# Attention over hashed buckets, rebuilt: maxima added in PSUM, turned scores, late division, a ring of banks

## The chip, the cores and the metric

One Trainium2 chip, eight cores. The 64 sequences are divided, eight to a core, and every core runs the same program on its own eight with no exchange between cores. A core has TensorE (PE, with its weight loads as PEld), VectorE (DVE), ScalarE (ACT), GpSimd (POOL) and SyncE, whose queue (SP) issues the transfers. Each runs its own list of instructions in order and waits on semaphores for the others. The metric is the device time of the slowest core in microseconds (us); less is better.

## What is computed

The reference, cut to what matters here:

```python
h = tower(tokens)      # embedding, then 4 layers: conv, scan h = 0.95 h + 0.05 bu, gate, norm
# attention on layernorm(h): 16 heads of 16 channels; 8 tables of 16 prototypes = 128 buckets
Q, K, V = heads(Wq), heads(Wk), heads(Wv)
projK    = einsum('bhtd,dp->bhtp', K, planes_T).reshape(Bx, H, Tx, l_tables, k_bits)
logitsK  = einsum('bhtlk,kr->bhtlr', tanh(projK) / scale, protos_T)
probsK   = softmax(logitsK, axis=-1).reshape(Bx, H, Tx, s)      # over the 16 of a table
bucket_K = einsum('bhts,bhtd->bhsd', probsK, K)
bucket_V = einsum('bhts,bhtd->bhsd', probsK, V)
scores   = einsum('bhtd,bhsd->bhts', Q, bucket_K) / sqrt(dim)
attn     = softmax(scores, axis=-1)                              # over the 128 buckets
out      = einsum('bhts,bhsd->bhtd', attn, bucket_V)
h = h + out @ Wo.T + bo
h = h + fp8_dense(layernorm(h))     # x rounded to fp8 e4m3, then 256x256, + bias
```

All numbers are float32. The tokens are 64 sequences of 128; a core holds T = 128 positions on its 128 partitions, for one sequence at a time, or for two at once where the width is 256.

## The kernel before

The tower of four layers comes first: STEPS = 16 steps, each for two sequences, on all engines. It ends at about 206 us, and the change leaves it as it is. The attention follows. It is written out by hand as bodies: `attention_body(i)` is run for i = -1 to 11 on each engine, and a body works on several sequences b at once, in stages. Body i makes the table logits of sequence i, the buckets and scores of sequence i - 1, the head outputs and the output projection of sequence i - 2, and the fp8 layer of sequences i - 3 and i - 4. What sets the order is the order of the code of each engine, and the waits. Bodies 0 to 7 hold logits, so these are the full ones; 8 to 11 finish what is left.

Products that must be exact to float32 are made in one of two ways. Either both operands are split in a high and a low part of type fp32r, and three products are summed (`three`, L1218), or the operands stay float32, and the profile shows each such matmul as two records. HQ = 4 heads (index j) share one set of 128 rows, 32 rows (W) each, of which 16 hold K or Q and 16 hold V; HC = 4 such sets (index c) make the 16 heads. A matmul whose operands sit on 32 rows uses a quarter of the array's rows, and one that writes 32 partitions uses a quarter of its columns.

The steps of a body, with the lines that the text speaks of:

- Logits (L1218, `bank<-uh_all,win_h`): TensorE makes the tanh values (`th_h`, `th_l`, split by ScalarE L637 and GpSimd L438) times a block-diagonal `protos` in four units of three matmuls, 512 columns each, into the four banks `big`. The bank of unit c holds set c.
- VectorE takes the largest of each table (`most_logits`, L933) and subtracts it (`shift_logits`, L941) into `e` (the tiles gate_all and u_all). ScalarE forms exp in place (`exp_logits`, L652). VectorE sums by table (`total`, L949) and inverts (L955), and GpSimd multiplies by the inverse, set by set (L448).
- Buckets (L1426): 16 float32 matmuls, each to 32 partitions of one bank. ScalarE copies them to `bkt` (`wc_raw`, L685), and TensorE also turns them for the later products (`bucket_turn`, L1528; copied to `bkv`, L703).
- Scores (L1411): 16 float32 matmuls on 32 rows each, in two halves of eight, into the same four banks as the logits. VectorE takes the largest (`most_scores`, L960), ScalarE makes exp with the maximum as bias, with the sum beside it, in 16 instructions (`exp_scores`, L670, tile x_res), VectorE inverts the sums (L965), GpSimd divides (`share_scores`, L431), TensorE turns the shares in 16 transposes (`turn_scores`, L1394), and ScalarE copies them out (L660, `pe_t`).
- Heads (L1515): 16 float32 matmuls, each to 32 partitions; then a split (L694 ScalarE, L1003 VectorE, 512 columns), and the output projection (L1218 `wo_h`, 12 matmuls, since half of the 512 rows hold nothing). VectorE adds the residual (L1023) and takes the statistics (L1028 to L1036).
- The fp8 layer: VectorE scales and rounds (L972 to L997), TensorE turns (L1448) and multiplies (L1438), and VectorE writes the result (L1013).
- Every two bodies: the norm of two sequences (L907 to L920, L424), its transposition (L1361), the projections for logits and queries (12 matmuls each, two of them to a body), and for keys and values once per body.

Small results go through two banks in turn (`even_bank`, `odd_bank`), and a few have a bank of their own.

## Time and profile before

| | us |
|---|---|
| median of 3 runs | 381.88 (381.76 to 382.09) |
| the profiled execution | 382.68 |
| its span, first to last instruction, slowest core | 380.9 (other cores from 377.9) |
| tower, until the last layer product | about 206 |
| bodies 0 to 7 and the rest | about 175 |

Over the whole span PE is busy 88%, DVE 85%, ACT 72% and POOL 69%. A row of the profile gives start and length in us, the engine, the line, the operation, output<-inputs by the names of the tiles, shapes, and how many instructions were merged. `[idle before <-releaser]` is how long the engine had stood idle, and who ended that. A name is that of the tile, and tiles are used again: the logits' tanh parts sit in `win_h`, their prototypes in `uh_all`, queries in `emb`, buckets in `wc_raw`, shares in `x_res`.

### The profile page before, as it was taken

How to read it: one execution, taken by the hardware profiler on the slowest of the kernel's cores; microseconds unless marked ns; L12 is line 12 of the kernel's file. 1: busy time of each engine (PE TensorE's matmuls, PEld its weight loads, DVE VectorE, ACT ScalarE, POOL GpSimd, SP SyncE). 2: the span in 40 equal slices, each digit the busy share in tenths (PEclk: the TensorE clock that was granted, in tenths of full speed). 3: DMA queues.
4: the chain of work that ended last, by engine and by line, in shares of the span. 5: the costliest groups of instructions: out<-in, count | busy, mean ns of one | idle time of the engine just before them, and what ended most of it. 6: DMA issues, size and time to landing. Idle time of an engine off the chain costs nothing.

```text
span 380.9 us, 8454 instructions; the slowest of 8 cores (377.9 to 380.9 us)
## 1 busy us (share of the span) xinstructions
PE 333.5 (88%) x2968; PEld 308.4 (81%) x2968; DVE 325.5 (85%) x755; ACT 273.6 (72%) x690; POOL 261.0 (69%) x233
## 2 busy tenths in 40 slices
PE   0489899999999999999994999999898979997782
PEld 0379799999999999999994997777777767875671
DVE  0488889999989999999997899699989998989764
ACT  2487977779878788887763554896868686967940
POOL 6433887688887798687796594956595757657521
PEclk9999899999999999999999798999999999999987
DMA  6933042110121111101000000000000000000000
GB/s 122 265 90 98 15 99 71 29 57 23 34 71 31 55 57 35 49 3 55 2 3 0 0 2 3 1 3 2 3 0 15 2 16 1 15 12 5 16 15 28
DMA packets 8474, 13.35 MB, mean 35 GB/s; under 512 B 2032, under 2 KB 4208, under 8 KB 8432
## 3 DMA queue, kind: packets, MB, share of 16 engines
q1 hardware_dynamic: 8048, 11.76, 11.1%
q0 software_dynamic: 384, 1.05, 1.0%
q8 instruction: 24, 0.39, 0.4%
q14 instruction: 18, 0.15, 0.1%
HBM read 11.75 MB, written 1.05 MB: 34 GB/s over the span
## 4 chain that ended last, share of the span: by engine, by line
PE 47%; DVE 34%; issue 6%; ACT 5%; POOL 5%; DMA 3%; DVEq 0%; POOLq 0%
PE bank L1218 25%; PE bank L1279 11%; DVE lmax L933 4%; DVE lsum L949 4%; PE bank L1234 4%; DVE nmx L960 3%; DVE u_all L941 2%; DVE gate_all L941 2%; ACT x_res L670 2%; POOL emb L354 2%; PE bank L1250 2%; PE bank L1252 2%; DMA emb<-in_tok_emb,idx 2%; DVE qv L997 2%; DVE nt L920 2%
## 5 line engine op out<-in xcount | busy, mean ns | idle before, releaser
L861 DVE SCALAR_TENSOR_TENSOR u_all<-bank,par,u_all 128x254 f32<-128x254 f32 (+2 forms) x192 | 77.0, 464 | 1.7 <-ACT u_all L558 1.5
L1218 PE MATMUL bank<-xh,win_h 128*128 128x256 f32 x256 | 54.4, 295 | 1.4 <-ACT xh L511 1.4
L1218 PE MATMUL bank<-xl,win_h 128*128 128x256 f32 x256 | 52.7, 288 | 0.0
L1218 PE MATMUL bank<-xh,win_l 128*128 128x256 f32 x256 | 52.7, 288 | 0.0
L670 ACT ACTIVATE x_res<-bank,nmx 128x128 f32<-128x128 f32 x128 | 45.8, 397 | 5.5 <-DVE nmx L960 5.4
L367 POOL TENSOR_TENSOR ul_all<-u_all,uh_all 128x512 fp32r<-128x512 f32 x32 | 41.4, 1295 | 8.2 <-ACT u_all L577 8.2
L373 POOL TENSOR_TENSOR yl<-u_all,yh 128x512 fp32r<-128x512 f32 x32 | 41.1, 1297 | 4.4 <-ACT yh L519 4.3
L1218 PEld LDWEIGHTS bank<-xh,win_h 128*128 128x128 f32 x256 | 41.2, 198 | 1.9 <-issue 1.8
L1218 PEld LDWEIGHTS bank<-xh,win_l 128*128 128x128 f32 x256 | 41.1, 197 | 0.0
L1218 PEld LDWEIGHTS bank<-xl,win_h 128*128 128x128 f32 x256 | 41.0, 197 | 0.0
L431 POOL TENSOR_TENSOR x_res<-x_res,srec 128x512 f32<-128x512 f32 x31 | 32.4, 1059 | 12.3 <-DVE srec L965 12.3
L1279 PE MATMUL bank<-wo_h,yh 128*128 128x256 f32 x128 | 36.4, 284 | 0.0
L1279 PE MATMUL bank<-wo_l,yh 128*128 128x256 f32 x128 | 36.2, 283 | 0.0
L1279 PE MATMUL bank<-wo_h,yl 128*128 128x256 f32 x128 | 36.2, 283 | 0.0
L361 POOL TENSOR_TENSOR xl<-x_res,xh 128x512 fp32r<-128x512 f32 x15 | 19.5, 1300 | 23.9 <-ACT xh L511 23.9
L558 ACT ACTIVATE u_all<-bank,par 128x256 f32<-128x256 f32 x64 | 32.7, 562 | 2.5 <-PE bank L1218 2.1
L519 ACT ACTIVATE yh<-u_all 128x512 fp32r<-128x512 f32 x32 | 20.0, 626 | 17.6 <-DVE u_all L811 17.6
L576 ACT ACTIVATE uh_all<-u_all 128x512 fp32r<-128x512 f32 x32 | 20.1, 627 | 14.5 <-DVE u_all L861 14.4
L670 ACT ACTIVATION_READ_ACCUMULATOR x_res<-bank,nmx 128x1 f32 x128 | 30.4, 237 | 0.0
L804 DVE SCALAR_TENSOR_TENSOR bank<-u_all,par,bank 128x256 f32<-128x256 f32 x64 | 29.0, 477 | 0.0
L448 POOL TENSOR_TENSOR u_all<-u_all,lrec 128x512 f32<-128x512 f32 x16 | 16.7, 1068 | 17.8 <-DVE lrec L955 17.8
L933 DVE TENSOR_REDUCE lmax<-bank 128x32 f32<-128x512 f32 x32 | 21.4, 678 | 5.1 <-PE bank L1218 5.1
(161 smaller groups left out, 1047.1 us busy)
## 6 DMA issues: line engine op xcount, KB each, us to landing
win_raw<-in_win SPq DMA_DIRECT2D x8, 512.0 KB, 5.7
wo_raw<-in_wo SPq DMA_DIRECT2D x4, 512.0 KB, 3.8
wc_raw<-in_wc SPq DMA_DIRECT2D x8, 128.0 KB, 2.8
out<-zn SPq DMA_DIRECT2D x8, 128.0 KB, 1.7
wb_raw<-in_wb SPq DMA_DIRECT2D x4, 128.0 KB, 4.9
protos<-in_protos SPq DMA_DIRECT2D x32, 0.2 KB
win_raw<-in_wq SPq DMA_DIRECT2D x1, 512.0 KB, 4.1
win_raw<-in_wkv SPq DMA_DIRECT2D x1, 512.0 KB, 4.3
```

The costliest lines, as they stand in the source:

```text
L367: nc.gpsimd.tensor_tensor(ul[s % 2][:, c], u[s % UB][:, c], uh[s % 2][:, c].bitcast(F32), ALU.subtract).then_inc(u_low, 1)
L373: nc.gpsimd.tensor_tensor(yl[:, c], u[s % UB][:, c], yh[:, c].bitcast(F32), ALU.subtract).then_inc(y_low, 1)
L431: nc.gpsimd.tensor_tensor(e2[:, j], e2[:, j], srec[:, j, :].unsqueeze(2).broadcast_to([P, HC, S]), ALU.mult).then_inc(share_in, 1)
L519: nc.scalar.activation(yh[:, c], u[s % UB][:, c], ACT.Copy).then_inc(y_high, 1)
L558: last = nc.scalar.activation(u[i % UB][:, m], xin[p][:, m % 2], ACT.Identity, bias=par[:, k_par, 16 + m:17 + m], scale=par[:, k_par, 4 * ...
L576: nc.scalar.activation(uh[i % 2][:, c], u[i % UB][:, c], ACT.Silu)
L670: last = nc.scalar.activation(e2[:, j, c, :], big[j][:, c * S:(c + 1) * S], ACT.Exp, bias=nmx[:, j, c:c + 1], accum_out=ssum[:, j, c:c + 1])
L804: nc.vector.scalar_tensor_tensor(hc[p][:, m % 2], u[s % UB][:, m], par[:, s // G, 20 + m:21 + m], hc[p][:, m % 2], ALU.mult, ALU.add).then ...
L861: nc.vector.scalar_tensor_tensor(dst[:, :, n:T], src[:, :, 0:T - n], par[:, k_par, 4 * m + 3 - n:4 * m + 4 - n], dst[:, :, n:T], ALU.mult, ...
L933: nc.vector.tensor_reduce(lmax[:, c, :], big[c][:].rearrange("p (a r) -> p a r", r=R), AX.X, ALU.max).then_inc(lmax_in, 1)
L1218: last = nc.tensor.matmul(outp, l(k), r(k), start=(n == 0), stop=(n == 3 * chunks - 1))
L1279: last = nc.tensor.matmul(z_of(s)[:, j, :], a[:, m, j * T:(j + 1) * T], w[b_][:, m, :], start=False, stop=(m == MC - 1 and n == 2), skip_g ...
```

## The change

Only the attention is rewritten. The parts are these.

- Logits: th (`th_f`) stays float32 and is not split. 16 float32 matmuls on 32 rows each (L1404) make them, four heads side by side, and the bank of index j holds the four sets of that head. `protos` is 128 wide.
- Maxima of logits: VectorE writes the negated maxima of all 32 tables of four banks into one 128x128 tile (`lmax`, in the space of `pos`), TensorE turns it (L1414), ScalarE copies it (L692, `planes`), and TensorE adds it to the logits that still stand in PSUM, by four matmuls of 512 columns on 32 rows each with a 0/1 matrix (L1422, `of_table`). ScalarE forms exp straight from PSUM (L703). The subtraction on VectorE (L941) is gone.
- Division of the table softmax: two instructions of 1,024 columns on GpSimd in place of four of 512.
- Scores: made as before (now all 16 at once, L1449) for their maxima alone. They are also made turned (L1470, buckets as stationary operand), the turned maxima are subtracted by 16 more matmuls (L1481), and ScalarE forms exp from PSUM (L741, four instructions of 512 columns, no sums). The 16 transposes, 16 accumulating exps, inversions and divisions are gone.
- The sum of the score softmax comes out of the head product, since the unused 16 columns of `bkv` hold ones. The heads are copied (L750), turned (L1516), divided there by VectorE (L1021, L1029, 256 columns), and turned back (L1524). The output projection has 6 matmuls and its split 256 columns.
- Banks: five (7, 4, 5, 6, 1) rotate for logits, scores and turned scores; three (0, 2, 3) rotate for all small results. Every use is entered in one list, `bank_users(i)`, from which the waits follow.
- A new order of the steps on each engine. Fixed at the start on VectorE: a 0/1 pattern and the ones in `bkv`.

The diff, cut to what the text speaks of:

```diff
-        big = [banks[7], banks[4], banks[5], banks[6]]
+        big = [7, 4, 5, 6, 1]
+        ring = [0, 2, 3]
@@ GpSimd
+                def shares(b, half):
+                    pool.wait_ge(lrec_in, 2 * b + half + 1)
...
+                    nc.gpsimd.tensor_tensor(ev, ev, rv, ALU.mult).then_inc(p_in, 1)
-                        nc.gpsimd.tensor_tensor(e2[:, j], e2[:, j], srec[:, j, :].unsqueeze(2).broadcast_to([P, HC, S]),
-                                                ALU.mult).then_inc(share_in, 1)
@@ ScalarE
-                            nc.scalar.activation(th_f[:, :, c], split, ACT.Tanh)
-                            last = nc.scalar.activation(th_h[:, :, c], split, ACT.Tanh)
+                            last = nc.scalar.activation(th_f[:, :, c], split, ACT.Tanh)
+                    def exp_logits(b, j):
...
+                        out_of_bank(nc.scalar.activation(
+                            e[b % 2][:, j], bank_of(what)[:].rearrange("p (c s) -> p c s", c=HC), ACT.Exp), what)
-                            last = nc.scalar.activation(e2[:, j, c, :], big[j][:, c * S:(c + 1) * S], ACT.Exp,
-                                                        bias=nmx[:, j, c:c + 1],
-                                                        accum_out=ssum[:, j, c:c + 1])
+                        out_of_bank(nc.scalar.activation(
+                            pe_t[:, j], bank_of(what)[:].rearrange("p (c t) -> p c t", c=HC), ACT.Exp), what)
@@ TensorE
+                    def logits(b):
+                        pe.wait_ge(protos_full, 1)
...
+                        for j in range(HQ):
+                            await_free(pe, ("l", b, j))
+                        for c in range(HC):
+                            for j in range(HQ):
...
+                                last = nc.tensor.matmul(bank_of(what)[:, c * S:(c + 1) * S], th_f[rows, b % TS, c, :],
+                                                        protos[rows, :], start=(c == 0), stop=(c == HC - 1),
+                                                        skip_group_check=True)
+                    def lower_logits(b):
+                        await_taken(pe, ("lt", b))
+                        pe.wait_ge(picks_made, 1)
+                        for j in range(HQ):
+                            rows, what = slice(j * W, (j + 1) * W), ("l", b, j)
+                            in_bank(nc.tensor.matmul(bank_of(what)[:], lmax_t[rows, :], of_table[rows, :], start=False,
+                                                     stop=True, skip_group_check=True), what)
+                    def buckets(b):
...
+                        pe.wait_ge(p_in, 2 * b + 2)
+                    def turned_scores(b):
+                        for j in range(HQ):
+                            await_free(pe, ("t", b, j))
...
+                    def lower_scores(b):
+                        await_taken(pe, ("nm", b))
...
+                    if live(i - 1):
+                        buckets(i - 1)
+                    if live(i):
+                        logits(i)
```

What the new order does on TensorE shows at the start of body 5 (sequence 5's logits, sequence 4's buckets). In the code order before, the keys and values (L1218, 512 columns, x4 and x2), then the logits (x12), the buckets, the turned norm, then shares of sequence 3 turned (L1394) between the two halves of the scores (L1411):

```order
L1218 MATMUL bank<-win_h,win_l 128x512 x4
L1218 MATMUL bank<-win_l 128x512 x2
L1218 MATMUL bank<-uh_all,win_h 128x512 x12
L1426 MATMUL bank<-gate_all,win_raw 32x128 x16
L1361 MATMUL bank<-ident,nt 128x128 x4
L1394 MATMUL bank<-ident,x_res 128x128 x4
L1438 MATMUL bank<-wc_h,qt 128x256 x2
L1438 MATMUL bank<-wc_hl,qt 128x256 x2
L1411 MATMUL bank<-wc_raw,emb 128x128 x8
L1394 MATMUL bank<-ident,x_res 128x128 x8
L1411 MATMUL bank<-wc_raw,emb 128x128 x8
L1394 MATMUL bank<-ident,x_res 128x128 x4
```

Now sequence 3's turned scores end body 4 (L1470, the maxima turned L1461, subtracted L1481), and body 5 begins with the buckets, ahead of the logits:

```order
L1470 MATMUL bank<-emb,wc_raw 128x128 x16
L1461 MATMUL bank<-ident,pos 128x128
L1481 MATMUL bank<-planes,x_res 128x128 x16
L1434 MATMUL bank<-gate_all,win_raw 32x128 x16
L1404 MATMUL bank<-protos,u_all 128x128 x16
L1542 MATMUL bank<-ident,qv 128x128 x2
L1367 MATMUL bank<-ident,nt 128x128 x4
L1506 MATMUL bank<-pe_t,bkv 32x128 x16
L1554 MATMUL bank<-wc_h,qt 128x256 x2
L1554 MATMUL bank<-wc_hl,qt 128x256 x2
L1222 MATMUL bank<-win_l,wp_h 128x256 x2
L1222 MATMUL bank<-win_l,wp_l 128x256 x2
```

The buckets stand ahead of the logits of the next sequence, and the heads follow early in the body, ahead of the projections.

On VectorE the start of body 6, before: the maxima of the logits (L933) alternate with the subtractions (L941), the maxima of the scores (L960) with the totals (L949):

```order
L933 TENSOR_REDUCE lmax<-bank 128x32 x2
L941 TENSOR_TENSOR gate_all<-bank,lmax 128x512
L965 RECIPROCAL srec<-ssum 128x4
L933 TENSOR_REDUCE lmax<-bank 128x32
L941 TENSOR_TENSOR gate_all<-bank,lmax 128x512
L933 TENSOR_REDUCE lmax<-bank 128x32
L941 TENSOR_TENSOR gate_all<-bank,lmax 128x512 x2
L1013 SCALAR_TENSOR_TENSOR zn<-bank,scal,wo_raw 128x256
L972 TENSOR_SCALAR wo_raw<-wo_raw,mv,rstd 128x256
L949 TENSOR_REDUCE lsum<-gate_all 128x64
L960 TENSOR_REDUCE nmx<-bank 128x4
L955 RECIPROCAL lrec<-lsum 128x64
```

Now (L991 the logits' maxima, L1021 and L1029 the division of the heads, L999 totals, L1007 inverses, L1014 the scores' maxima):

```order
L991 TENSOR_REDUCE pos<-bank 128x32 x4
L1045 TENSOR_SCALAR wo_raw<-wo_raw,mv,rstd 128x256
L1079 SCALAR_TENSOR_TENSOR zn<-bank,scal,wo_raw 128x256
L1049 TENSOR_SCALAR wo_raw<-wo_raw,scal 128x256
L1021 RECIPROCAL orec<-bank 128x16
L1029 TENSOR_TENSOR x_res<-bank,orec 128x256
L1051 TENSOR_SCALAR wo_raw<-wo_raw 128x256
L999 TENSOR_REDUCE lsum<-gate_all 128x64 x2
L1037 TENSOR_TENSOR wc_hl<-bank,wc_h 128x256
L1007 RECIPROCAL lrec<-lsum 128x64
L1014 TENSOR_REDUCE pos<-bank 128x4 x4
L1058 TENSOR_SCALAR wo_raw<-wo_raw 128x256
```

All maxima of the logits stand in one row, both totals in another, and the four maxima of the scores stand between the two inverses.

## Rows read from the trace of the kernel before

**Rows 1.** Busy time by stretch: us, PE, PEld, DVE, ACT, POOL, granted clock, DMA share, GB/s.
```profile
0.00:205.80 205.80, 186.30 (x1508) 183.98 (x1508) 173.16 (x434) 156.87 (x298) 152.37 (x127) 0.99 0.21 58
205.80:218.60 12.80, 9.20 (x48) 8.55 (x47) 10.82 (x29) 4.63 (x9) 7.67 (x7) 0.73 0.00 0
218.60:229.70 11.10, 11.10 (x75) 10.02 (x74) 11.03 (x16) 6.19 (x10) 10.89 (x10) 1.00 0.01 1
229.70:336.20 106.50, 95.71 (x990) 81.02 (x989) 96.74 (x200) 81.24 (x284) 70.95 (x70) 0.98 0.02 5
336.20:349.60 13.40, 11.01 (x162) 8.24 (x161) 13.38 (x27) 10.14 (x36) 7.49 (x8) 1.00 0.03 11
349.60:381.00 31.40, 20.24 (x192) 16.64 (x192) 20.37 (x53) 14.54 (x55) 11.60 (x14) 0.86 0.05 18
```

**Rows 2.** Chain that ended last, in order of time: start, us, what.
```profile
191.10 1.44 PE bank L1218 x12
...
229.75 1.20 DVE lmax L933 x2
...
336.21 0.75 DVE lmax L933 x2
```

**Rows 3.** Groups by line and form, bodies 4 and 5 (280.44 to 318.54 us).
```profile
L670 ACT ACTIVATE x_res<-bank,nmx 128x128 f32<-128x128 f32 x32 | 11.4, 384 | 2.4 <-DVE nmx L960 2.4
...
L1218 PE MATMUL bank<-uh_all,win_h 128*128 128x512 f32 x25 | 6.2, 390 | 0.0
L960 DVE TENSOR_REDUCE nmx<-bank 128x4 f32<-128x512 f32 x8 | 5.4, 676 | 0.0
L933 DVE TENSOR_REDUCE lmax<-bank 128x32 f32<-128x512 f32 x8 | 5.3, 677 | 1.4 <-PE bank L1218 1.4
...
L941 DVE TENSOR_TENSOR gate_all<-bank,lmax 128x512 f32<-128x512 f32 x4 | 2.6, 680 | 0.0
...
L949 DVE TENSOR_REDUCE lsum<-gate_all 128x64 f32<-128x1024 f32 x2 | 2.4, 1204 | 0.0
...
L955 DVE RECIPROCAL lrec<-lsum 128x64 f32<-128x64 f32 x4 | 2.2, 539 | 0.0
...
L997 DVE TENSOR_TENSOR qv<-wo_raw 128x256 f32<-128x256 f32 x2 | 1.8, 913 | 0.1
...
L1023 DVE TENSOR_TENSOR wo_raw<-bank,xt 128x256 f32<-128x256 f32 x2 | 0.8, 388 | 0.0
```

**Rows 4.** Timeline of bodies 4 and 5: start, us, engine, line, merged instructions.
```profile
300.30 1.08 PE L1426 MATMUL bank<-gate_all,win_raw 128*32 128x128 f32 x32
...
301.32 0.66 PE L1361 MATMUL bank<-ident,nt 128*128 128x128 f32 x4
...
305.52 1.16 PE L1411 MATMUL bank<-wc_raw,emb 32*128 32x128 f32 x16
305.63 1.07 ACT L660 ACTIVATE pe_t<-bank 128x512 f32<-128x512 f32 x2
...
306.61 0.66 PE L1394 MATMUL bank<-ident,x_res 128*128 128x128 f32 x4
...
310.77 0.54 DVE L955 RECIPROCAL lrec<-lsum 128x64 f32<-128x64 f32 x1
...
311.39 2.13 POOL L448 TENSOR_TENSOR u_all<-u_all,lrec 128x512 f32<-128x512 f32 x2 [0.69 <-DVE lrec L955]
```

**Rows 5.** Timeline from body 0 to body 1.
```profile
217.70 2.99 PE L1218 MATMUL bank<-uh_all,win_h 128*128 128x512 f32 x12
...
230.91 1.08 PE L1426 MATMUL bank<-gate_all,win_raw 128*32 128x128 f32 x32
...
234.69 1.45 PE L1411 MATMUL bank<-wc_raw,emb 32*128 32x128 f32 x16 [0.63 <-DVE u_all L941]
```

**Rows 6.** Timeline near the end: the last sequence's scaling and rounding.
```profile
372.33 0.41 DVE L972 TENSOR_SCALAR wo_raw<-wo_raw,mv,rstd 128x256 f32<-128x256 f32 x1 [0.66 <-POOL rstd L464]
...
375.28 0.42 DVE L997 TENSOR_TENSOR qv<-wo_raw 128x256 f32<-128x256 f32 x1
```

More of the change, by code:

```diff
@@ L248, in live @@
             return 0 <= b < SEQS
-        def next_fills(i):
-            if not live(i + 1):
-                return []
-            return [("q0", i), ("q1", i), ("kv", i + 1)] if i % 2 == 0 else [("p0", i + 1), ("p1", i + 1), ("kv", i + 1)]
-        order = {}
-        count = [0, 0]
-        for i in range(-1, SEQS + 2):
-            first = [("bucket", i - 1)] if live(i - 1) else []
-            turns = [("turn", j, i - 2) for j in range(HQ)] if live(i - 2) else []
-            new = next_fills(i)
-            for what in first + turns + new[0:2] + ([("bucket_turn", i - 1)] if live(i - 1) else []) + new[2:]:
-                bank = sum(count) % 2
-                count[bank] += 1
-                order[what] = bank, count[bank]
@@ new lines, in build @@
+        place = {}
+        fills, frees = [0] * 8, [0] * 8
+        phase, turn_of = 0, 0
+        for i in range(-2, SEQS + 4):
+            for what in bank_users(i) if i >= -1 else [("nt", 0)]:
+                if what[0] in "lst" and len(what) == 3:
+                    bank = big[phase % len(big)]
+                    phase += 1
+                else:
+                    bank = ring[turn_of % len(ring)]
+                    turn_of += 1
+                place[what] = bank, frees[bank], fills[bank]
+                frees[bank] += 1
+                fills[bank] += 2 if what[0] == "l" else 1
@@ new lines, in bank_of @@
+        def bank_of(what):
+            return banks[place[what][0]]
+        def await_free(eng, what):
+            bank, before, _ = place[what]
+            if before:
+                eng.wait_ge(taken[bank], before)
+            elif bank == 0:
+                eng.wait_ge(conv_tap, 6 * PAIRS * STEPS)
+            elif bank == 1:
+                eng.wait_ge(z_normed, TS * STEPS)
+            elif bank in (2, 3):
+                eng.wait_ge(gated, PAIRS * STEPS)
+            elif bank in (4, 5):
+                eng.wait_ge(y_full, PAIRS * STEPS)
+            elif bank == 6:
+                eng.wait_ge(z_normed, TS * (STEPS - 1))
+            else:
+                eng.wait_ge(scanned, STEPS)
@@ L294, in build, with await_filled, in_bank, out_of_bank @@
+        def await_filled(eng, what, times=1):
+            bank, _, before = place[what]
+            eng.wait_ge(filled[bank], before + times)
+        def await_taken(eng, what):
+            bank, before, _ = place[what]
+            eng.wait_ge(taken[bank], before + 1)
+        def in_bank(ins, what):
+            ins.then_inc(filled[place[what][0]], 1)
+        def out_of_bank(ins, what):
+            ins.then_inc(taken[place[what][0]], 1)
         with nc.Block() as block:
@@ L654, in take_turned @@
[L654 to L673 removed]
+                        out_of_bank(last, what)
@@ L675, in take_buckets @@
                     def take_buckets(b):
-                        what = ("bucket", b)
+                        what = ("b", b)
                         await_filled(act, what)
@@ L1397, in scores @@
[L1397 to L1415 removed]
+                        in_bank(last, what)
```

905 lines of the change are left out of this document (450 added, 455 removed).

## The prediction

> **What bounds the kernel now.** I read the stretches first. The tower, up to 205.8 us, has PE busy 186.3 of it, and the change leaves it alone [rows 1]. All that can move lies in the 175 us behind it. In the order of time, the chain shows body 1's maxima starting at 229.75 and body 7's at 336.21 [rows 2], so a full body takes 17.7 us. In that stretch DVE is busy 96.7 of 106.5 us and PE 95.7 [rows 1]: two engines at 90%, and neither has a long wait. The last 31.4 us, behind body 7, are a chain of single steps with PE and DVE at 65% [rows 1].
>
> **What the parts take away.** DVE loses four subtractions a body of 0.6 each (0.68 as recorded, 0.08 of it under the next), four small inversions (0.1 each, an estimate, since they are a fraction of the 0.54 of the 64-wide one) and half of the heads' split (0.3, the difference of 0.68 at 512 and 0.39 at 256 columns) [rows 3], 3.1 in all; it gains the division of the heads (0.15 and 0.4). DVE goes from 16.1 a body (96.7 / 6) to about 13.6. ACT loses 16 exps of 0.38 with their accumulator reads, and four copies out of the turn [rows 3, 4], more than it gains in two small copies and one of the heads; it falls far below the rest. POOL loses the score division and keeps two share instructions of about 2.1 each [rows 4].
>
> PE: the logits were 12 matmuls of 512 columns. A 12 of 256 takes 1.44 [rows 2], so they cost 2.9. Now they are 16 on 32 rows. Their price must come from the scores: eight such matmuls give 16 records in 1.16 [rows 4]. A turn of full height steps by 0.11 (four of them 0.66, of which 0.3 is the way through the array) [rows 4], which would make 16 records 1.8 one after another; they go two at a time, one per row group in use. The buckets, with four column groups, put 32 records in 1.08, so four at a time [rows 4]. With four row groups I take the same, eight steps of 0.11, with the change of form 1.09 until the next kind starts (305.52 to 306.61 [rows 4]). The upper bound is two at a time, 2.0. The four lowering matmuls of 512 columns are two steps of 0.43, 1.06 with the way through; two at a time they would be 1.9. By the form then: logits 1.1 for 2.9, scores 1.1 for 2.1, turned scores and their lowering 2.1 for 16 turns at 1.9, lowering of logits 1.1 new, turns of the maxima and heads 1.0 new, projection 0.7 for 1.4. That is 7.1 for 8.3, and the sum falls by 1.2, from 16.0 (95.7 / 6) to 14.8. On SP's queue only the output weights shrink, loaded under the tower, and the result transfers wait for the same step; nothing of that is on the path.
>
> **What sets the end then.** Neither sum. The new order makes a ring: the buckets of sequence i - 1 stand ahead of the logits of i on PE, and they wait for the second share instruction of POOL. An even body, from one bucket start to the next, goes:
> - PE: buckets 1.01 (300.30 to 301.32 [rows 4]), logits 1.09, turn of the fp8 input 0.37 (two steps of 0.11 and a change of form), heads 1.01 (as the buckets), fp8 layer 0.48 and projection 1.44 (4 and 12 at the 0.12 of [rows 2]), 5.4 in all. The maxima on DVE (start at 2.1, four of 0.6) are done at 4.6, hidden.
> - turn of the maxima 0.28, copy of 128 columns on ACT 0.38 [rows 3], lowering 1.06, hand-overs of 0.05 to 0.1 (310.77 + 0.54 to 311.39 is 0.08 [rows 4]): 7.2.
> - two exps 1.07 (as the two of 512 columns [rows 4]): 8.3. The other two are under the totals.
> - DVE: two totals of 1.13 to 1.2 [rows 3], split of the heads 0.35, inverse 0.5, four maxima of the scores 2.4 (two start 0.6 apart in the 1.20 of [rows 2]), one rounding step of about 0.2, inverse 0.54: 14.6.
> - POOL: 2.1 and hand-overs: 16.8.
>
> A second ring has the same length: the third maximum frees a bank at 13.3, then turned scores 1.1, turn of maxima and copy 0.8, lowering 1.1, three exps 1.6, which makes 17.9, and the next logits, needing that bank, stand at 16.8 + 1.0. What a cheaper share would bring, this one keeps.
>
> An odd body adds the turned norm, 0.44 on PE, and its low part between the maxima, and from body 5 on the turn of the heads waits for the result of an older sequence to leave its bank: 17.2 to 17.5. Body 1 has no heads or rounding, 16.3, body 7 no projections, 16.5. Bodies 1 to 7: 16.3 + 16.6 + 17.2 + 16.8 + 17.5 + 16.6 + 16.5 = 117.5.
>
> **The start.** Logits of body 0 began at 217.70 [rows 5], behind the key projection, and do so now; the second tanh and its split on POOL were hidden there. Maxima until 221.4, lowering until 223.3, exps 1.1, totals 2.3, inverse 0.5: the first share instruction starts at 227.2 and the second ends at 231.4. The buckets were at 230.91 [rows 5] and are at 231.4, but what was done ahead of them, the logits of body 1, now stands behind. So 231.4 + 117.5 = 348.9 for the last buckets, where they ended at about 349.6 before.
>
> **The tail.** It has new steps in a row: heads copied, turned, divided, turned back, split. From the last buckets: older heads and their way to the output 4.4, scores until 5.5, maxima 2.5, turned scores 1.1, turn of the maxima and copy 0.8, lowering 1.1, four exps 2.1, with hand-overs 13.4, heads 1.1, copy 0.6, turn 0.65, division 0.6, turn back 0.45, split 0.8, projection 0.9, sum and statistics with a rounding step between 1.7, power 0.7: 21.0. From the scaling on nothing is changed, 380.9 - 372.33 = 8.6 [rows 6]. Together 29.6, against 31.4. The end is 348.9 + 29.6 = 378.5, so 2.4 under the span of 380.9. The profiled execution took 382.68, 0.8 over the median; the same 2.4 off the median, 381.88, is 379.5.
>
> **The rivals.** (a) Faster, 374: DVE and POOL hinder each other now. The rounding step at L997 takes 0.91 beside a busy POOL and 0.42 in the tail [rows 3, 6]. POOL's work falls by 4 us a body, and if the ring's DVE steps gain 0.3 and its many hand-overs and changes of form cost half of what I put down (0.4), seven bodies give 5 us more. Against it: the reductions, most of the ring, show one duration everywhere.
> (b) Slower, by narrower row groups. Two groups side by side is what the rows show, four in rows is not shown, only four in columns [rows 4]. The ring holds logits and their lowering, 1.95 us of such steps. At two at a time it gains 1.8 a body, 13 in all: 392. It decides from 0.35 a body, where the saving is gone. The Trainium skill, "TensorE: Matmul & The Clock Gate", section "Measured speedup vs the span model", has four row tiles at 3.07 times one, not 4; by that rule the two steps would cost 0.55 more a body and the time would be 383. No row here has four row groups.
> (c) Slower, by the clock. In 205.8 to 218.6 PE was busy 9.2 of 12.8 us and its granted clock fell to a mean of 0.73 [rows 1], which means long parts at 1.2 GHz; at 234.69, behind short waits, 16 records took 1.45 in place of 1.16 [rows 4, 5]. Now PE waits about 2 us ahead of the buckets at 231.4 and nearly 1 us at each body's end. A body at 1.2 GHz adds the PE part of the ring once more, about 5.5: one such body gives 385.
> (d) The gain is not there: the ring is one step longer than I see (a bank waited for, an exp behind a copy), 0.3 a body: 381.6.
>
> **How the numbers follow.** The forecast 379.5 has 0.42, (a) 0.18, (b) 0.14, (c) 0.12, (d) 0.14. A measurement tells 0.2%, 0.8 us, from no change, so faster means under 381.1 and slower over 382.6. The forecast counts as faster in 0.40 and same in 0.02; (a) is faster; of (d) 0.10 is same and 0.04 slower; (b) and (c) are slower. That makes 0.58, 0.12, 0.30. The range goes from 373.5, most of (a), to 386, which takes in (d), one body of (c) and half of the 13 us of (b), and leaves out its full price.
>
> **What the profile would show.** Right: the tower ends at 206 as before; first row-tiled logits at 217.7, buckets of body 1 at about 231; bodies of 16 to 17.5; POOL's share as releaser of the buckets and 16 logits as one block of 1.1; ACT far from full. Wrong: the lowering of 512 columns taking 1.9 or more, a granted clock under 0.9 between 230 and 350, PE idle over 1.5 a body, or bodies near 15, which would say that a ring is shorter than I put it.

## The result and the profile after

| | before | after |
|---|---|---|
| median | 381.99 us (4 runs, 381.76 to 382.32) | 389.15 us (4 runs, 388.07 to 389.95) |
| ratio | 1 | 1.0182, 95% interval 1.0168 to 1.0196 |
| span of the profiled execution, by core | 377.9 to 380.9 | 381.7 to 387.0 |
| mean granted clock, by core | 0.970 to 0.981 | 0.954 to 0.980 |

The change makes the kernel 7.2 us slower. The forecast was 379.5 with a range to 386.0, so both the sign and the range are wrong. The forecast span was 378.5 and the span is 387.0. Medians here are over all executions of a run, while ratios and their intervals leave out those in which a whole die ran slower at a lower clock, which befalls the kernel before too (without them run 2 below has 387.85 us and run 9 386.42).

The spans of the cores in the changed kernel, and the granted clock of each:

```profile
core 1: 387.0 us, clock 0.954
core 2: 385.0 us, clock 0.959
core 3: 381.7 us, clock 0.980
```

The program is the same on each, and the order of span is the order of clock. Before, all eight lay within 3 us. So there are two losses: one that the best core has too, and one that grows with the lost clock, 5.3 us between core 3 and core 1. Of these 5.3, 1.5 stand already at the start of the attention (the first logits start at 216.01 on core 3 and at 217.53 on core 1; in the kernel before, at 214.73 on core 7 and 217.70 on core 5), and 3.7 arise in body 7 and behind it. The stretches of core 1 answer to [rows 1], with the same columns:

```profile
0.00:205.80 205.80, 186.64 (x1508) 184.26 (x1508) 174.20 (x442) 156.46 (x298) 152.46 (x128) 0.99 0.21 57
...
231.30:336.70 105.40, 92.15 (x1510) 74.49 (x1510) 82.38 (x160) 49.05 (x106) 36.48 (x28) 1.00 0.02 6
336.70:352.80 16.10, 11.86 (x184) 9.21 (x188) 13.65 (x26) 4.96 (x12) 6.38 (x5) 0.85 0.03 11
352.80:387.00 34.20, 20.28 (x260) 15.13 (x253) 16.32 (x46) 8.57 (x19) 3.81 (x6) 0.70 0.05 17
```

The tower is unchanged. In the middle DVE has fallen to 78%, ACT to 47% and POOL to 35%, while the clock is full: the work did go away. The last two rows hold the second loss, a clock of 0.85 and 0.70. Core 3 has 1.00 and 0.80 in them, so it too loses clock in the last one.

The groups of bodies 3 and 4 on core 1 (265.3 to 299.9 us), which answer to [rows 3]:

```profile
L991 DVE TENSOR_REDUCE pos<-bank 128x32 f32<-128x512 f32 x8 | 5.1, 684 | 2.1 <-PE bank L1404 2.1
L1014 DVE TENSOR_REDUCE pos<-bank 128x4 f32<-128x512 f32 x8 | 4.8, 664 | 0.0
L741 ACT ACTIVATE pe_t<-bank 128x512 f32<-128x512 f32 x9 | 4.7, 602 | 2.3 <-PE bank L1481 2.3
...
L1470 PE MATMUL bank<-emb,wc_raw 32*128 32x128 f32 x64 | 2.3, 282 | 1.0 <-DVE pos L1014 1.0
L1481 PE MATMUL bank<-planes,x_res 32*128 32x128 f32 x64 | 2.3, 283 | 0.7 <-ACT planes L734 0.7
```

No group is long, but each engine now waits for another in turn: DVE for TensorE, ScalarE for TensorE, TensorE for DVE and for ScalarE. The chain that ended last, through body 4, shows who stands on the path (start, us, what):

```profile
284.40 1.17 PE bank L1404 x32
...
287.62 1.44 PE bank L1222 x12
...
289.61 1.06 PE bank L1422 x5
...
291.89 0.93 DVE lsum L999
...
294.57 0.46 DVE lrec L1007
295.02 1.75 DVE pos L1014 x3
296.77 0.09 issue
296.86 1.17 PE bank L1470 x32
...
298.66 1.17 PE bank L1481 x29
...
300.35 1.09 ACT pe_t L741 x2
301.44 0.14 issue
301.57 1.17 PE bank L1404 x32
```

From logits to logits 17.17 us, and neither POOL's share (L463) nor the buckets (L1434) is in it. This is the second ring of the prediction: totals, inverse, three maxima of the scores, turned scores, their lowering, three exponentials, and the bank for the next logits. Bodies 1 to 7, from buckets to buckets, take 17.33, 16.81, 17.59, 17.16, 17.93, 17.17 and, where the clock holds, 16.6 us. The time behind the tower, cut at buckets, then divides like this (the changed kernel at full clock is core 1 of the run with fillers, below):

| from, to | before | forecast | after, full clock | after, core 1 |
|---|---|---|---|---|
| buckets of sequence 0 to those of 6 (six bodies) | 107.2 | 101.0 | 104.0 | 104.0 |
| those of 6 to those of 7 (body 7) | 8.1 to 11.0 | 16.5 | 16.6 | 18.1 |
| those of 7 to the end (the tail) | | 29.6 | 30.0 | 33.6 |
| those of 6 to the end | 42.8 | 46.1 | 46.7 | 51.7 |

Before, the buckets of sequence 7 stand in body 7 itself, in pieces, each after its share:

```profile
338.15 1.08 PE L1426 MATMUL bank<-gate_all,win_raw 128*32 128x128 f32 x32
...
346.28 0.64 PE L1426 MATMUL bank<-u_all,win_raw 128*32 128x128 f32 x16
...
349.15 0.42 PE L1426 MATMUL bank<-u_all,win_raw 128*32 128x128 f32 x8 [0.64 <-POOL u_all L448]
```

Afterwards they stand ahead of body 8 and wait for the whole ring of body 7. So the change does save 3.2 us in six bodies, where 6.2 were hoped for; the way from there to the end is 3.9 longer at full clock, and 9.0 on core 1. No core kept its clock in the tail: it takes 31.4 to 31.8 us on four of them and 33.4 to 33.6 on the other four, where it takes 30.0 on every core of the run with fillers.

The end of body 7 on core 1:

```profile
348.51 2.09 PE L1470 MATMUL bank<-emb,wc_raw 32*128 32x128 f32 x32 [1.24 <-DVE pos L1014]
349.75 1.93 POOL L463 TENSOR_TENSOR u_all<-u_all,lrec 128x1024 f32<-128x1024 f32 x1 [1.06 <-DVE lrec L1007]
349.85 2.11 DVE L1065 TENSOR_TENSOR wo_raw<-wo_raw 128x256 f32<-128x256 f32 x1
351.37 2.09 PE L1481 MATMUL bank<-planes,x_res 32*128 32x128 f32 x32 [0.37 <-ACT planes L734]
...
377.55 0.41 DVE L1045 TENSOR_SCALAR wo_raw<-wo_raw,mv,rstd 128x256 f32<-128x256 f32 x1 [0.66 <-POOL rstd L475]
...
380.89 0.42 DVE L1065 TENSOR_TENSOR wo_raw<-wo_raw 128x256 f32<-128x256 f32 x1
```

Blocks that take 1.17 us elsewhere take 2.09: TensorE runs at 1.2 GHz there. On core 0 the same two blocks take 1.17. The row at 377.55 answers to [rows 6].

### The profile page after: what moved, and what is told of

It is laid out like the page before. It is cut to its first block, busy times and chain, and to the rows that moved or that the text cites. A ratio compares the mean times of both kernels' runs of the same rounds, so it can differ in the third digit from the quotient of the medians.

```text
span 387.0 us, 9497 instructions; the slowest of 8 cores (381.7 to 387.0 us)
## 1 busy us (share of the span) xinstructions
PE 329.9 (85%) x3592; PEld 299.7 (77%) x3592; DVE 303.5 (78%) x708; ACT 228.7 (59%) x452; POOL 213.8 (55%) x178
## 4 chain that ended last, share of the span: by engine, by line
PE 64%; DVE 14%; ACT 8%; issue 7%; DMA 3%; POOL 3%; ACTq 0%; DVEq 0%; POOLq 0%
PE bank L1222 26%; PE bank L1283 10%; DVE lsum L999 4%; DVE pos L1014 4%; PE bank L1238 3%; PE bank L1470 3%; PE bank L1481 3%; ACT pe_t L741 3%; PE bank L1404 2%; DMA emb<-in_tok_emb,idx 2%; PE bank L1422 2%; PE bank L1256 2%; PE bank L1254 2%; PE bank L1271 2%; PE bank L1506 2%
## 5 line engine op out<-in xcount | busy, mean ns | idle before, releaser
L1222 PEld LDWEIGHTS bank<-xh,win_l 128*128 128x128 f32 x256 | 41.3, 198 | 0.0
L391 POOL TENSOR_TENSOR xl<-x_res,xh 128x512 fp32r<-128x512 f32 x15 | 19.5, 1302 | 24.2 <-ACT xh L535 24.2
L463 POOL TENSOR_TENSOR u_all<-u_all,lrec 128x1024 f32<-128x1024 f32 x8 | 15.5, 1932 | 30.6 <-DVE lrec L1007 30.6
L463 POOL TENSOR_TENSOR gate_all<-gate_all,lrec 128x1024 f32<-128x1024 f32 x8 | 15.4, 1933 | 28.6 <-DVE lrec L1007 28.6
L991 DVE TENSOR_REDUCE pos<-bank 128x32 f32<-128x512 f32 x32 | 20.1, 683 | 12.2 <-PE bank L1404 12.2
L1283 PEld LDWEIGHTS bank<-wo_h,yh 128*128 128x128 f32 x128 | 24.6, 192 | 0.0
L1283 PEld LDWEIGHTS bank<-wo_l,yh 128*128 128x128 f32 x128 | 24.6, 192 | 0.0
```

What stands on the lines that cost most here:

```text
L391: nc.gpsimd.tensor_tensor(xl[s % XB][:], x_res[:, :, tokens(s)], xh[s % XB][:].bitcast(F32), ALU.subtract).then_inc(x_low, 1)
L463: nc.gpsimd.tensor_tensor(ev, ev, rv, ALU.mult).then_inc(p_in, 1)
L991: nc.vector.tensor_reduce(lmax[:, W * j:W * (j + 1)], bank_of(what)[:].rearrange("p (a r) -> p a r", r=R), AX.X, ALU.max, negate=True).the ...
L1222: last = nc.tensor.matmul(outp, l(k), r(k), start=(n == 0), stop=(n == 3 * chunks - 1))
L1283: last = nc.tensor.matmul(z_of(s)[:, j, :], a[:, m, j * T:(j + 1) * T], w[b_][:, m, :], start=False, stop=(m == MC - 1 and n == 2), skip_g ...
```

## The experiments

The theory (A) is this: the second ring sets the bodies, the first (POOL's second share, the buckets, the logits behind them) is nearly as long, and the clock takes some 5 us more on the slowest core, since TensorE has less to do and waits more. A period is the time from one body's logits to the next's. The rivals (B) are that the first ring (POOL's share) or an engine's sum sets the bodies, and that the spread of the cores is no matter of the clock. Ratios are to the kernel before; the changed kernel has 1.0182.

**1. Logits ahead of the buckets.**

```diff
-                    if live(i - 1):
-                        buckets(i - 1)
                     if live(i):
                         logits(i)
+                    if live(i - 1):
+                        buckets(i - 1)
```

> Edit: TensorE issues the logits of body i ahead of the buckets of body i-1; nothing else moves. In the changed kernel the buckets stand at 283.01, the third exponential of the scores (L741) ends near 284.2, and the logits start at 284.40 after an idle 0.32 us that ends with ScalarE's L741. Theory A, the second ring binds (logits wait for the third exponential, which waits for the lowering of the scores): the buckets lie beside the exponentials, so logits ahead of them start at the same moment, the period stays at 17.25 us, the time moves by less than 1 us. Theory B, the first ring binds (POOL's second share, the buckets, the logits behind them): the logits no longer stand behind 1.08 us of buckets, the period falls by about 1.0 us, the time by 6 to 7 us.

402.57 us, ratio 1.0534 (1.0516 to 1.0551). Neither expectation held: it is 13 us slower. B is out, since the logits wait for the same exponential as before, and now for longer. On core 0:

```profile
252.27 1.17 PE L1404 MATMUL bank<-protos,u_all 32*128 32x128 f32 x32 [1.74 <-ACT pe_t L741]
253.38 1.08 PE L1434 MATMUL bank<-u_all,win_raw 128*32 128x128 f32 x32
```

The buckets no longer fill TensorE's wait (0.34 and 0.32 us became one of 1.74), and they stand 1.08 us in the part behind the logits where TensorE has no gap. So at full clock bodies 2, 3 and 4 take 17.40, 18.40 and 18.19 in place of 16.80, 17.38 and 17.17; and most others ran partly at 1.2 GHz and took some 18.9 to 20.4, body 1 even 20.3 to 23.8. Clocks of the cores: 0.930 to 0.951. So part of the 13 us is the clock, and no run parts the two.

**2 to 4. One ring shortened, the other, both.**

```diff
+                    if half:
+                        ev, rv = ev[:, 0:4], rv[:, 0:4]
                     nc.gpsimd.tensor_tensor(ev, ev, rv, ALU.mult).then_inc(p_in, 1)
```

```diff
                         turned_scores(i - 1)
                         turn_score_max(i - 1)
-                        lower_scores(i - 1)
```

> Edit: POOL's second share (L463, 1.93 us) covers 4 of its 64 groups of 16, so it costs about 0.3 us; the divided logits of the rest stay undivided. Theory A (second ring binds, the first is as long as it within 0.3 us): the first ring gets 1.6 us shorter and the period does not move or moves by at most 0.3 us, time within 2 us of the changed kernel, and the rounding step L1065 beside the share falls from 2.11 to about 0.4 us. Theory B (POOL's share sets the end of each body): seven bodies shorter by up to 1.6 us each, 8 to 11 us faster.

> Edit: the maxima of the scores are still taken and turned, but not added to the turned scores (L1481, 1.17 us, left out); the exponentials follow the turned scores at once. Theory A (two rings of nearly one length): the second ring gets 1.7 us shorter and the first takes over at once, period down by 0.3 us or less in bodies 1 to 7; the tail holds the lowering twice on its chain and gains 1.5 to 2.5 us; together 2 to 5 us faster. Theory B (only the second ring is near the end): period down by 1.2 us or more, 10 us or more faster.

> Edit: both of the two edits before, the short second share and no lowering of the scores. Theory A (two rings of one length): only now do the bodies get shorter, by 1.2 to 1.7 us each, together with the tail 10 to 14 us faster than the changed kernel, more than the sum of the two single edits. If the effects merely add, or each single one already brings its share, a single ring binds and the theory falls. If even both bring under 4 us, a third thing (the sum of VectorE's or TensorE's work) sets the period.

The second share multiplies only 4 of the 64 groups, and without the lowering the maxima of the scores are not subtracted, so runs 2 to 4 leave work out.

The time from logits to logits, bodies 1 to 6, on a core that kept its clock (for the run without lowering no core did; its values at full clock are given):

| | periods | time, ratio |
|---|---|---|
| changed kernel | 17.05 16.80 17.38 17.17 17.92 17.17 | 389.15, 1.0182 |
| short second share | 17.05 16.75 17.39 17.17 17.92 17.17 | 388.40, 1.0117 (1.0077 to 1.0157) |
| no lowering | 16.47 16.20, then disturbed | 393.50, 1.0297 (1.0271 to 1.0323) |
| both | 16.21 15.90 16.53 16.31 17.06 16.31 | 379.72, 0.9930 (0.9912 to 0.9948) |

A share shorter by 1.6 us changes no body by more than 0.05; it only starts body 1 earlier (13.98 in place of 15.61 from the logits of body 0), as there is no second ring yet. The lowering and its hand-overs, 1.7 us, bring 0.6 in bodies 1 and 2 and 0.38 in the later ones (17.54 and 16.77 on core 3 in bodies 5 and 6, where its clock was full, and the full-clock values of run 5 below), and both together bring 0.86 a body on average, where 1.2 to 1.7 were expected. So the second ring binds, the first lies 0.4 to 0.6 us under it (0.3 was expected), and something third is not far below. What that is, no run tells. Both gave 9.4 us in all, under the 10 to 14 expected; their clock in the tail is 0.70 as well.

The short share also shortens a step of VectorE. L1065 takes 0.42 to 0.47 us on core 4, where it takes up to 2.11 in the changed kernel. As no body is shorter for it, its long durations lie off the path.

The run without lowering should have been 2 to 5 us faster and is 4 us slower. It leaves work out, and loses. Every core of every execution has a mean clock of 0.920 to 0.953, where the changed kernel has 0.953 to 0.980. Its stretch 231 to 333 us on core 4, one of the worst (core 3 has 0.97 in it):

```profile
231.00:333.00 102.00, 87.63 (x1181) 71.25 (x1185) 72.16 (x143) 45.88 (x99) 30.86 (x24) 0.88 0.02 6
```

and two rows of it, the buckets and logits of body 3:

```profile
264.27 1.94 PE L1434 MATMUL bank<-gate_all,win_raw 128*32 128x128 f32 x32 [1.68 <-POOL gate_all L463]
266.13 2.09 PE L1404 MATMUL bank<-protos,u_all 32*128 32x128 f32 x32
```

The clock is 0.88 in bodies in which the changed kernel has 1.00. A body partly at 1.2 GHz takes 17.3 to 20.0.

**5. The same with fillers.**

```diff
                         turn_score_max(i - 1)
-                        lower_scores(i - 1)
+                        for _ in range(5):
+                            nc.tensor.matmul(bank_of(("s", i - 1, 3))[:, 0:P], ident[:], ident[:], start=True,
+                                             stop=True, skip_group_check=True)
```

> Edit: as the run without lowering of the scores (L1481 left out, 393.5 us, ratio 1.030, with blocks of 2.09 us and a clock of 0.93 to 0.95), but five filler matmuls of 128x128 stand in its place behind the turned maxima, into a free bank, off the chain. Theory A (that run lost its gain to the clock, which fell in bodies 2 to 6 once 1.17 us of TensorE's work a body was gone): the blocks of bodies 1 to 7 are back at 1.17 us, periods 16.2 to 17.3, clock 0.96 or more, time 382 to 386. Rival B (the missing lowering itself lengthens a wait): still 391 or more.

381.83 us, ratio 0.9982 (0.9969 to 0.9995). Five matmuls without a use in each body make this kernel 11.7 us faster. The same stretch on core 4:

```profile
231.00:333.00 102.00, 91.09 (x1370) 75.18 (x1374) 81.71 (x159) 49.87 (x107) 35.26 (x28) 1.00 0.02 6
```

TensorE is busy 3.5 us more of 102 and its clock is full. The loss was the clock. At full clock the periods are 16.47, 16.20, 17.00, 16.79, 17.54, 16.79, which is 0.4 to 0.6 under the changed kernel. The logits no longer wait for ScalarE, and the buckets wait for POOL's share: now it is the first ring.

**6 and 7. Fillers in the changed kernel, from body 7 on or from body 9 on.**

```diff
+                    def fill(bank, times):
+                        for _ in range(times):
+                            nc.tensor.matmul(bank[:, 0:P], ident[:], ident[:], start=True, stop=True,
+                                             skip_group_check=True)
...
+                    if i == SEQS - 1 or i == SEQS:
+                        await_free(pe, ("t", i - 1, 0))
+                        fill(bank_of(("t", i - 1, 0)), 4)
                     if live(i - 1):
                         turned_scores(i - 1)
```

> Edit: the changed kernel with filler matmuls of TensorE (identity by identity, 128x128, into a PSUM bank that nobody uses at that time, estimated 0.2 us each from the 128x128 operations of the trace), 11 in the waits of body 7, 5 in body 8, 15 in body 9, 6 and 16 in bodies 10 and 11, each group ahead of a wait of TensorE that the trace shows idle. No result changes. Theory A (a clock that falls where TensorE waits costs the slowest cores about 5 us): the granted clock of the stretch from body 7 on rises from 0.70 to 0.90 or more on the slow cores, the cores come within 2 us of each other, the slowest falls from 387 to 382 to 383 us of span, 3 to 5 us faster. Rival B (the spread is latency or DMA, and fillers only stand in the way): no gain or 1 to 3 us slower.

> Edit: the same fillers but only from body 9 on (those of bodies 7 and 8 left out). Theory A: the 1.2 GHz stretch at 348 to 355 us on the slow cores stays (the block of 32 still 2.09 us there), the end of the tail is at full clock; 1 to 3 us faster, so that the difference to the run with fillers in body 7 tells what the lost clock in body 7 costs (about 2.3 us). Rival B as there: no gain.

384.49 us, ratio 1.0054 (1.0038 to 1.0071), and 386.21 us, ratio 1.0097 (1.0080 to 1.0113). Cores of the first:

```profile
core 1: 381.7 us, clock 0.987
core 2: 379.5 us, clock 0.995
core 3: 382.2 us, clock 0.987
```

and the place on core 1 where the block had taken 2.09 us:

```profile
346.95 1.05 PE L1562 MATMUL bank<-ident 128*128 128x128 f32 x8
348.35 1.17 PE L1470 MATMUL bank<-emb,wc_raw 32*128 32x128 f32 x32 [0.35 <-issue]
```

As A said: 4.7 us back, of them 1.7 from fillers in bodies 7 and 8 and 2.9 from those behind. From 336.70 us on core 1 has a clock of 1.00. Without fillers in body 7 (run 7) the blocks on core 0 still take 2.09 and body 7 18.13. The cores lie within 3 us of each other again, not quite within the 2 expected. What stays, 0.54%, is in the main the length of the bodies and of the end.

**8 and 9. A shorter second ring with nothing left out.**

```diff
-                    if live(i - 2):
-                        heads_low(i - 2)
                     if live(i):
                         total_reciprocal(i, 0)
...
                         most_scores(i - 1, 3)
+                    if live(i - 2):
+                        heads_low(i - 2)
@@ TensorE
                         turned_scores(i - 1)
                         turn_score_max(i - 1)
+                    if live(i - 2):
+                        attention_rest(i - 2)
+                    if live(i - 1):
                         lower_scores(i - 1)
```

> Edit: VectorE's low part of the heads (L1037, 0.41 us) is taken behind the four maxima of the scores instead of ahead of them, and the two matmuls of the output projection that need it stand on TensorE between the turned maxima and the lowering of the scores, where it waits 0.37 us now. Theory A (the second ring runs through the totals, the reciprocal, the maxima of the scores, the lowering and three exponentials): maxima and all behind them come 0.41 us earlier, the period falls from 17.25 by 0.3 to 0.45, 2 to 3 us faster than the changed kernel where the clock stays. Rival B (TensorE's own work or POOL's share sets the period): no change in the period.

394.29 us, ratio 1.0298 (1.0264 to 1.0332), where 2 to 3 us less than the changed kernel was expected. The waits explain a part. In the even bodies, here body 2 on core 1:

```profile
260.86 0.51 PE L1535 MATMUL bank<-wo_h,wc_h 128*128 128x256 f32 x2 [2.01 <-DVE wc_hl L1037]
```

The first part of the output projection needs no low part, but it takes a bank of the rotation of three that the low part (L1037) frees. The order of `bank_users` made the step that I had moved out of the path a condition of one in it. On core 1 bodies 3 and 5 take 17.06 and 17.59, 0.33 less than in the changed kernel, and the even ones 18.0 to 18.4; on the slowest core the clock fell besides (a block of 2.09 at 261.73), and they take 19.5 to 19.7.

The cure moves the second half of the query projection (`q1`) ahead of the turned shares, on TensorE, on ScalarE and in the list of banks:

```diff
-                + [("on", i - 2)] * live(i - 2)
                 + [("q1", i)] * (i % 2 == 0 and live(i))
+                + [("on", i - 2)] * live(i - 2)
```

> Edit: the low part of the heads behind the maxima of the scores as in the run before this (period 17.06 and 18.4 us in turn, 394.3 us; in the even bodies TensorE waited 2.01 us for L1037, since the bank of the output projection is the one that this low part frees), and now the second half of the query projection stands ahead of the turned shares in the even bodies, on TensorE, on ScalarE and in the rotation of the three banks, so that the output projection takes a bank that was freed long before. Theory A (second ring through the maxima of the scores): the wait of 2 us is gone, all behind the totals comes 0.41 us earlier, period 16.7 to 17.0 in place of 17.25, 2 to 3 us faster than the changed kernel, at the clock that it has (386 to 387). Rival B (TensorE's work sets the period once the bank is free): 17.25 as before, 389.

387.42 us, ratio 1.0087 (1.0035 to 1.0139). Periods 17.06, 16.47, 17.06, 16.84, 17.59, 16.83: each from body 2 on is 0.32 to 0.34 shorter, for 0.41 us taken off the chain. This is the clearest sign that the path goes through VectorE's list between totals and maxima. The mean of the six is 16.98, within the 16.7 to 17.0 expected; the time, 386.42 in the executions that the ratio counts, is 2.7 us under the changed kernel, as expected.

**10. Both together.** The diffs are those above.

> Edit: that kernel and the fillers of body 7 and the tail together (without those between turned maxima and lowering). If both effects are what theory A says (0.4 us a body on the second ring, about 4.7 us of clock), they add: 381 to 383 us, level with the kernel before the change or a little under. If the fillers stand in the way of the new order, 384 or more.

382.09 us, ratio 0.9989 (0.9972 to 1.0007). The effects add, as expected. That is level with the kernel before, and 7 us under the changed kernel, with all of the computation in place.

**11. The second share of body 0 on VectorE.**

```diff
                         shares(i, 0)
-                        shares(i, 1)
+                        if i:
+                            shares(i, 1)
@@ VectorE, body 0, behind total_reciprocal(0, 1)
+                        nc.vector.tensor_tensor(ev, ev, rv, ALU.mult).then_inc(p_in, 1)
```

> Edit: the kernel with both, and in body 0 alone the second share is multiplied on VectorE instead of POOL (POOL's two shares stand 3.83 us on the path there, from 227.31 to the buckets at 231.28; the run with a short second share began body 1 earlier by 1.64). If VectorE can work beside POOL's share, buckets of body 0 come 1.9 us earlier; if it is held up until POOL's first share has ended, as L1065 (2.11 us in place of 0.41) makes likely, they come 0.5 to 0.9 us earlier. Expected 0.5 to 0.9 us faster than without; rival: nothing, as the product takes VectorE 2 us beside POOL.

382.16 us, ratio 0.9981 (0.9956 to 1.0007): inconclusive in the time. In the trace (core 3) the product takes 2.00 us on VectorE beside POOL's 1.94, and the buckets start 3.17 us behind the first share, where it was 3.97.

```profile
224.99 1.94 POOL L463 TENSOR_TENSOR gate_all<-gate_all,lrec 128x1024 f32<-128x1024 f32 x1 [2.73 <-DVE lrec L1008]
...
226.01 2.00 DVE L1150 TENSOR_TENSOR gate_all<-gate_all,lrec 128x1024 f32<-128x1024 f32 x1
```

The logits of body 1 gain only 0.32 of the 0.80 (15.29 for 15.61 from those of body 0).

**12. The kernel before, with fillers.**

```diff
+                    if i == SEQS + 2:
+                        fill(18)
                     if live(i - 3) and i != SEQS:
                         turn_input()
```

> Edit: the kernel before the change with the same fillers (128x128 matmuls of the identity, 0.23 us each) in the waits of its tail: 3 ahead of the last heads, 18 ahead of the last turned input (where TensorE waits 4.40 us for VectorE's L997), 2 ahead of the last two low-precision layers. Theory A (the clock costs the changed kernel some 4.7 us because the change took TensorE's work out of bodies whose waits stayed; the kernel before loses it only in the last 10 us, where its operations of the output layer take 0.80 in place of 0.50): the fillers give this kernel 0.3 to 1.2 us, 381.2 to 382.2, and the changed kernel with fillers (384.5) stays 2 us or more behind. Rival B (the clock costs both kernels the same): 378 or less.

382.17 us, ratio 0.9987 (0.9978 to 0.9996), 0.5 us faster, as A said. From the buckets of sequence 6 to the end it takes 41.3 to 42.1 us, by core, where the kernel before takes 42.0 to 43.0 and the changed kernel with fillers 46.5 to 46.7. With fillers on both sides the change stands at 1.0054 to 0.9987: of its 1.8%, about 0.7 is what the new order costs with the waits filled, and the other 1.1 is the clock (1.3 lost by the changed kernel, 0.1 by the old one). The old kernel's clock is not quite full even so: in 350 to 380 us it rose from 0.83 to 0.88 on its cores to 0.89 to 0.99, so the 0.7 may be a little too small.

## Why the prediction was wrong, step by step

The span was forecast at 378.5 and is 387.0. Of the 8.5 us missed, the bodies make 3.1 and the tail 0.4 at full clock, and the lost clock of core 1 in body 7 and the tail makes 5.1; the start gives back 0.1. Two steps failed: the bodies were summed by the first ring, with terms a little small, where the second ring sets them; and body 7 and the tail were priced at full clock, where core 1 has 0.85 and 0.70.

**The start: right.** The two shares and the buckets of body 1:

```profile
227.31 3.84 POOL gate_all L463 x2
231.15 0.14 issue
231.28 1.08 PE bank L1434 x32
232.36 0.78 issue
233.15 1.17 PE bank L1404 x32
```

227.2 and 231.4 were forecast.

**The prices on TensorE: right.** Four row groups work side by side: logits, scores, turned scores and their lowering are one block of 1.17 each, 1.11 until the next kind (284.40 to 285.51), for 1.09 forecast. The lowering of the logits takes 1.06, as forecast. So rival (b) is out. The fillers give what a float32 matmul of 128 columns at full height costs in a row, 0.22 us (14 records in 1.73, 28 in 3.29), so 16 are 3.6 and the block of 1.11 is 3.2 times as fast. The second figure of (b), 383, was badly worked: it set 3.07 against a full 4, but the forecast block of 1.09, with its change of form, stood for no more than 3.3 times. The Trainium skill, "TensorE: Matmul & The Clock Gate", section "Measured speedup vs the span model", has 3.07 times for four row tiles, at 512 columns; by that rule the block was 1.16, an estimate, and the trace agrees within 0.05 us.

**The sums: nearly right.** 105.4 us hold 6.1 bodies, so DVE has 82.38 / 6.1 = 13.5 (13.6 forecast) and PE 15.1 (14.8). Neither alone was the bound, as said, since a shorter ring shortened the bodies.

**The ring: the step that failed first, 3.1 us.** The second ring was put down at 17.9 from the buckets, "the same length" as the first, and then left out of the sum, which followed the first, 16.8 and 17.2 to 17.5 a body. Counted from logits to logits, as it closes, it was 16.9 by my own terms and 17.17 by the trace of body 4: TensorE up to the turned maxima 4.50 (4.39 by the terms), up to the start of the totals 7.49 (7.3), up to the turned scores 12.46 (12.3), up to the last logits 17.17. So each term was within 0.2 and the sum 0.3 short. The choice of the ring cost only 0.1 a body (16.9 for 16.8), the size of its terms the rest. The odd bodies were 0.4 short and body 6 0.6, as the prediction gave it 0.2 less than body 4 and it took the same. Five bodies (2 to 6) missed by 1.95 together. Body 1 missed by 1.03, on something else: with the buckets in place at 231.28 the logits stand 1.87 behind them, not 1.0, and the turned norm comes with them, so that TensorE has another 1.46 of issue at 234.91, where the row in the chain names no releaser. That was not tested. Body 7 missed by 0.13 at full clock. In all 120.6 for 117.5. So at full clock, from the buckets of sequence 0 to the end, bodies and tail leave 0.7 us of loss (103.98 + 46.67 against 107.24 + 42.75), where the forecast has 2.9 of gain behind a start that costs 0.5.

**The tail: near at full clock, in part by luck.** 29.6 was forecast. With fillers core 1 needs 381.7 - 351.66 = 30.0: 22.0 until the scaling (21.0 forecast) and 8.0 behind it (8.6), two misses that offset each other. In the changed kernel it needs 387.0 - 353.39 = 33.6.

**The clock: the step that failed second, 5.1 us.** Rival (c) had the mechanism, but 0.12 of the chance. Its price, 5.5 us for one whole body at 1.2 GHz, is near the 5.1 lost only by luck, since the loss was put together otherwise. It looked for it at 231 us and at the body ends. There the clock of core 1 stays at 1.00; core 5 did lose it in body 1 (its next buckets, at 247.00, take 1.76), for 0.7 us. On core 1 it fell in body 7, where no projections fill TensorE's waits (0.62, 0.93, 1.08 and 1.24 us), and in the tail. The tail was priced with durations at full clock although [rows 1] had 0.86 for it already, with PE busy 20.24 of 31.4; now PE is busy 20.28 of 34.2 at 0.70. In the sum: 378.5 - 0.1 for the start + 3.1 for the bodies + 0.4 for the tail is 381.9 at full clock (core 1 with fillers, whose buckets stood 0.2 earlier, has 381.7); 1.5 for body 7 (18.1 for 16.6) and 3.6 for the tail (33.6 for 30.0) at the lost clock of core 1 make 387.0, which is the span. A kernel ends with its slowest core, and in all four executions that core had a mean clock of 0.954.

**Rival (a)**, less hindrance between DVE and POOL: the opposite. POOL works less, but its instructions are 1.93 long and not 1.07 (two in 2.13 [rows 4]), and L1065, 0.42 alone, takes 2.11 beside one. This lies off the path: with the short second share it is gone and no body is shorter. **Rival (d)** is what happened in the bodies, with 0.2 to 0.6 a body for the 0.3 put down (1.0 in body 1, 0.1 in body 7). Its time, 381.6, compares with the 384.49 of the changed kernel with fillers.

**What was tested and what was not.** The two rings are shown by runs 2 to 5 and 9, the clock by 3, 5, 6, 7 and 12. Open are the third thing that holds the bodies when both rings are shortened, and the wait ahead of the logits of body 1. Why the clock falls on core 1 and not on core 3 in one execution, and on others in the next, is not settled.

## What to carry to other kernels

Where several loops close through the same engine, write each from its own start to its own start and take the longest, body by body; two of nearly one length mean that a cut in either brings little. A change that takes work from TensorE but leaves the waits may lose more by the clock than it saves, most on the worst of eight cores; look at the granted clock of the stretches where TensorE already waits, and try a few matmuls into a free bank. With banks in a rotation, moving a step also moves what it frees.

## What the runs showed of the hardware

- Less matmul work can be slower. 1.17 us less a body cost 4.4 us (389.15 to 393.50), and five useless matmuls in its place gave 11.7 back. TensorE had been busy 87.63 of 102 us at a clock of 0.88, and then 91.09 at 1.00.
- The clock fell though no single wait of TensorE in body 7 was over 1.24 us. The Trainium skill, "TensorE: Matmul & The Clock Gate", section "A second HAM failure mode: psum-queue depth-cycling", tells of a clock that swings because TensorE idles often and shortly between groups of matmuls. The trace agrees: with the waits filled, the clock of core 1 was 1.00 from 336.70 us on. But core 0 had the same waits of 1.08 and 1.24 us without a loss in body 7.
- A two-input operation of VectorE is held up by a long one of POOL until that has ended: L1065 took 2.11 beside 1.93 us of POOL (349.85 to 351.96, POOL 349.75 to 351.68), 0.42 alone, and 0.42 to 0.47 throughout on core 4 once POOL's second share was cut short (run 2). The Trainium skill, "GPSIMD Engine Reference", section "1. Specifications", has the SBUF interface of GpSimd shared with VectorE for instructions with two SBUF inputs. The trace agrees. L1150, with 2.00 us of which 0.92 lie beside POOL's share, fits this, but no row shows it alone.
